# Deeper probability rings, value matmuls three steps behind the scores, and the outputs' normalisation on GpSimd

## The chip, the cores and the metric

One core of a Trainium2 chip. The metric is the device time of one execution in microseconds. Engines: TensorE (PE), VectorE (DVE), ScalarE (ACT), GpSimd (POOL) and SyncE (SP), which issues all the DMAs here. They run beside each other and wait on semaphores.

## The reference, cut to what matters

```python
x = x + 0.5 * ffn(layernorm(x))      # 2 shared experts + 8 routed ones, top 2
x = x + attention(layernorm(x))
x = x + 0.5 * ffn(layernorm(x))      # the same weights again
# x: [1, 2048, 128] float32
def attention(x):                    # 16 heads of 64
    k, v = split((x @ w_kv_down) @ w_kv_up);  q = x @ w_q
    att = softmax(where(causal, (q @ k.T) / 8, -inf))
    return (att @ v) @ w_out
```

All ten experts are computed densely and weighted.

## The kernel before, in words

Precision: matmuls run on a rounded format (float32r), so each factor that must be exact is split into a rounded part (`hi`) and the rest (`lo`), and products are built from two or three passes.

The attention takes the heads in eight pairs, a head A and a head B. One head is 40 steps. `head_steps` lists them: for each of four groups of 512 queries, all key tiles of 128 up to the diagonal (4, 8, 12 and 16 steps), so a group (a "unit" when counted with its head) ends at steps 3, 11, 23 and 39. All engines walk the same 80 steps of a pair in their own written order; what belongs to a finished unit is put some steps behind its end by the constants in L95. In a step:

- PE computes the scores of step n into `bank[n % 2]` (L1173 and L1174, on the diagonal also a mask by L1177). It may also project a piece of the next pair (L1099, L1104), and compute a chunk of the next head's row maxima (L1126). Then it does the value matmuls (`weigh`, L1196 to L1198) of step n - 2, which wait for that step's split.
- ACT takes the exponential of the bank twice: in full to `prob` (L652, two buffers) and rounded to `prob_hi` (L654, four buffers). Beside it, ACT rounds the other head's keys and queries (L603) in the first steps of head A, stages the projections in the first steps of head B (L603, L611, L616, L617), and copies a finished unit to `raw` (L642).
- DVE subtracts the two (`split_prob`, L910) to `prob_lo` (two buffers), reduces the chunks of maxima (L844 on the diagonal, with the mask added within the reduction, and L847), and serves finished units: reciprocal (L870), multiplication (`normalise`, L879), addition of an output projection (L887).
- POOL subtracts the rounded keys, queries (`split_lo`, L510) and values (L517) in the first steps of either head.
- SP moves a unit's row of sums to 64 partitions, gathers the inverses in DRAM and spreads them to 64 partitions (`spread_inverse`, L354, L356, L359). The duplicates of a head's keys and queries (L332, L333), row maxima and weights go in the same queue, each in its place in the written order.

A unit multiplied by its inverse sums stands in `oT`. In head B, when both heads' halves of a group are there, PE multiplies them with `wo_pair` (`out_project`, L1210) and DVE adds to `yT`. In the last pair `yT` goes back to the residual by transposes (L1221) and an addition (L893).

Memory is reused: in the attention the halves of FFN weight W1 hold queries, keys, values and the probability buffers, so W1 is loaded and split a second time for the second FFN. Six of ten `lo` halves of W2 stay (`w2_lo_kept`), four lie under head B's values and are made again. In the last pair SP loads W1 of experts 0 to 3 after it has spread unit 5 (L383 to L387), and POOL splits them (`split_w1`, a cast L479 and a subtraction L467) after all its work of the pair (L535 to L537).

Of the kernel before, what the change touches and what calls it, by code (L numbers as in the profile page):

```python
# [28 lines left out]
P = 128  # L29
# [18 lines left out]
def macaron_kernel(nc, x, w_kv_down, w_kv_up, w_q, w_out, rW, rb, W1, b1, W2, b2, sW1, sb1, sW2, sb2, out):  # L48
# [45 lines left out]

    WEIGH_LAG, COPY_LAG, INVERT_LAG, NORM_LAG, PROJECT_LAG, RETURN_LAG = 2, 3, 6, 12, 14, 16  # L95

    with ExitStack() as ctx:
        def sb(name, shape, dt=F32):
            return ctx.enter_context(nc.sbuf_tensor(name, shape, dt))

        def sem(name):
            return ctx.enter_context(nc.semaphore(name))
# [15 lines left out]
        V1 = TILES * (DH + 1)  # L118
        W2_KEPT = ALL - 2 * V1 // HID
        w2_lo_kept = sb("w2_lo_kept", [P, W2_KEPT, HT, P], F32R)  # L120
        v_B = sb("v_B", [P, 2 * V1], F32R)
# [66 lines left out]
        w_rows = [nc.dram_tensor(f"w_rows_{f}", [E, T], F32).ap() for f in range(2)]  # L188

        def w2_lo(e):  # L190
            if e < W2_KEPT:
                return w2_lo_kept[:, e, :, :]
            at = (e - W2_KEPT) * HID
            return v_B[:, at:at + HID].rearrange("p (h d) -> p h d", d=P)
# [71 lines left out]
        def _(sp):  # L266
# [16 lines left out]
            def load_w2(f, e):  # L283
                n = e if f == 0 else ALL + e - W2_KEPT
# [77 lines left out]
            def pair_body(p, first=False, last=False):  # L362
# [30 lines left out]
            for p in range(1, PAIRS - 1):  # L393
                pair_body(p)
            pair_body(PAIRS - 1, last=True)
            spread_inverse(PAIRS, -1)
            for e in range(T // HID, ALL):
                load_w1(1, e)
            for e in range(W2_KEPT, W2_KEPT + 2):
                load_w2(1, e)  # L400
            store_weights(1)
            for e in range(S, ALL):
                spread_weight(1, 0, e)
                if S + 2 <= e < S + 4:
                    load_w2(1, e - S - 2 + W2_KEPT + 2)
            spread_weights(1)
# [8 lines left out]
        def _(pool):  # L415
# [36 lines left out]

            def rstd(norm):
                for g in range(GROUPS):
# [15 lines left out]
            def lo_w2(f, e):  # L470
                pool.wait_ge(w2_loaded[e], 16 * f + 16)
                pool.wait_ge(w2_hi_ready, e + 1)
                pool.tensor_tensor(w2_lo(e), w2_raw(e), w2_hi[:, e, :, :].bitcast(F32),
                                   ALU.subtract).then_inc(w2_lo_ready, 1)
# [39 lines left out]
            def split_v_B(p, half):  # L514
# [19 lines left out]
            pair_body(PAIRS - 1, last=True)  # L534
            pool.wait_ge(pv_mm, 2 * NS * (PAIRS - 1) + NS + CR_PV)  # L535
            for e in range(T // HID):
                split_w1(e)  # L537
            rstd(2)
            pool.wait_ge(pv_mm, 2 * NS * PAIRS + CR_PV)
            for e in range(T // HID, ALL):  # L540
                split_w1(e)
                if e == T // HID:
                    second_choice(1)
            for e in range(W2_KEPT, ALL):
                lo_w2(1, e)
# [3 lines left out]
        def _(act):  # L549
# [94 lines left out]
            def pair_body(p, first=False, last=False):  # L644
                for n in range(2 * NS):
# [4 lines left out]
                    act.wait_ge(st_mm, 2 * NS * p + n + 1)  # L650
                    act.wait_ge(prob_split, 2 * NS * p + n - 2 + 1 + CR_PS)
                    act.activation(prob[:, n % 2, 0:width], bank[n % 2][:, 0:width], ACT.Exp, scale=SCALE)  # L652
                    act.wait_ge(pv_mm, 2 * NS * p + n - 4 + 1 + CR_PV)
                    act.activation(prob_hi[:, n % 4, 0:width], bank[n % 2][:, 0:width], ACT.Exp, scale=SCALE)\  # L654
                       .then_inc(exp_done, 1)
# [26 lines left out]
        def _(dve):  # L682
# [188 lines left out]

            def normalise(p, u):

                unit, g = UNITS * p + u, u % GROUPS
                lo, hi = HALF["AB"[u // GROUPS % 2]]
                dve.wait_ge(inv_spread, 16 * unit + 16)
                if not (isinstance(p, int) and p == 0) and 0 <= u < GROUPS:
                    dve.wait_ge(op_mm, GROUPS * (p - 1) + g + 1)
                dve.tensor_tensor(oT[lo:hi, g, :], raw[0:DH, u % 2, :], inv_all[u % 2][:], ALU.mult)\  # L879
                   .then_inc(normalised, 1)  # L880

            def add_projected(p, g):
# [21 lines left out]
            def split_prob(p, n):  # L904

                g, j = STEPS[n % NS]
                width = (GQ * g + GQ - max(GQ * g, j)) * P
                dve.wait_ge(exp_done, 2 * NS * p + n + 1 + CR_ST)
                dve.wait_ge(pv_mm, 2 * NS * p + n - 2 + 1 + CR_PV)
                dve.tensor_tensor(prob_lo[:, n % 2, 0:width], prob[:, n % 2, 0:width],  # L910
                                  prob_hi[:, n % 4, 0:width].bitcast(F32), ALU.subtract).then_inc(prob_split, 1)

# [9 lines left out]
            def pair_body(p, first=False, last=False):  # L922
                for n in range(2 * NS):
# [55 lines left out]
        def _(pe):  # L979
# [29 lines left out]
            def ffn(f):  # L1009
# [170 lines left out]
            def weigh(p, n):  # L1180
# [7 lines left out]
                if s == 0:  # L1188
# [99 lines left out]
```

## Time and profile before

| | |
|---|---|
| median of three runs | 1546.78 us (1546.32 to 1546.84) |
| profiled execution | 1542.45 us, its span 1540.7 us |
| PE busy | 1458.1 us |
| DVE busy | 1237.2 us |
| ACT busy | 1169.2 us |
| POOL busy | 279.2 us |
| granted TensorE clock, mean | 0.977 of 2.4 GHz |

In the trace the attention's score matmuls run from 305.5 us to 1274 us; before and after them stand the two FFNs. The end of a matmul is modelled, with its way through the array, so consecutive matmuls of the trace overlap, and PE counts as busy in short waits. "Idle before, released by" names the event that came last.

### The profile page before, as it was taken

Reading aid. Unit: us, or ns where it says so; the run is one execution under the profiler, and the core shown is the slowest. Engines: PE = TensorE matmul, PEld = TensorE weight load, DVE = VectorE, ACT = ScalarE, POOL = GpSimd, SP = SyncE. Lnnn points to the kernel's source line nnn. Section 1 sums busy time; section 2 is a strip of 40 time slices with the busy share of each in tenths; the row PEclk is TensorE's granted clock in tenths of the full one; section 3 lists DMA queues with packets and bytes.
Section 4 is the critical chain, followed back from the end, with each engine's and each line's share of the span. In section 5 each row is a group of like instructions: output and inputs, shape, how many; then the busy total and the mean of one; then the engine's idle time right before and its main releaser. Section 6 shows DMA issues by size and latency. Waiting matters only on the chain.

```text
span 1540.7 us, 22642 instructions
## 1 busy us (share of the span) xinstructions
PE 1458.1 (95%) x6716; PEld 1039.4 (67%) x6716; DVE 1237.2 (80%) x2477; ACT 1169.2 (76%) x2302; POOL 279.2 (18%) x233
## 2 busy tenths in 40 slices
PE   8999997899999999999999999999999996999998
PEld 6788885466656656666666665665666665788886
DVE  7977777697987988889789788798788876877776
ACT  5888884388778687787777867867878783888886
POOL 4400001432032030130221203203203022400000
PEclk8999999799999999999999999999999996999999
DMA  3411110110120110101101101012011010311111
GB/s 92 134 40 41 41 34 13 33 37 9 38 46 8 35 36 19 39 14 41 39 10 44 35 14 40 8 39 46 6 39 28 22 42 25 98 35 49 34 34 48
DMA packets 47941, 57.15 MB, mean 37 GB/s; under 512 B 14864, under 2 KB 30914, under 8 KB 45762
## 3 DMA queue, kind: packets, MB, share of 16 engines
q1 hardware_dynamic: 47840, 55.95, 14.0%
q8 instruction: 46, 0.75, 0.2%
q14 instruction: 55, 0.45, 0.1%
HBM read 37.32 MB, written 1.31 MB: 25 GB/s over the span
## 4 chain that ended last, share of the span: by engine, by line
PE 75%; DVE 8%; ACT 8%; issue 6%; DMA 3%; SPq 0%; POOL 0%; DVEq 0%; ACTq 0%; POOLq 0%
PE bank L1196 7%; PE bank L1126 6%; PE bank L1198 6%; PE bank L1197 6%; PE bank L1173 6%; PE bank L1174 6%; PE bank L1037 5%; PE bank L984 5%; PE bank L1038 5%; PE bank L1039 5%; PE bank L985 5%; PE bank L986 5%; PE bank L1099 4%; DMA sums<-raw 3%; DVE w_hi L910 2%
## 5 line engine op out<-in xcount | busy, mean ns | idle before, releaser
L652 ACT ACTIVATE hbuf<-bank 128x512 f32<-128x512 f32 (+3 forms) x640 | 343.0, 536 | 212.6 <-PE bank L1174 99.0
L910 DVE TENSOR_TENSOR w_hi<-hbuf,w_hi 128x512 fp32r<-128x512 f32 (+3 forms) x640 | 423.6, 663 | 96.2 <-ACT w_hi L654 55.4
L654 ACT ACTIVATE w_hi<-bank 128x512 fp32r<-128x512 f32 (+3 forms) x640 | 340.8, 532 | 0.0
L847 DVE TENSOR_REDUCE max_part<-bank 128x1 f32<-128x512 f32 x384 | 261.4, 685 | 23.7 <-PE bank L1126 20.5
L574 ACT ACTIVATE hbuf<-bank,b1T 128x512 f32<-128x512 f32 x320 | 225.1, 703 | 57.9 <-PE bank L986 47.6
L799 DVE TENSOR_TENSOR q_rows_B<-hbuf,q_cross_B 128x512 fp32r<-128x512 f32 x160 | 115.5, 729 | 52.2 <-ACT q_cross_B L576 51.7
L844 DVE CUSTOM_DVE_ANT_0 bank<-bank,mask_qk 128x128 f32<-128x128 f32 (+3 forms) x256 | 125.4, 493 | 32.5 <-PE bank L1126 32.0
L799 DVE TENSOR_TENSOR k_rows_B<-hbuf,k_cross_B 128x512 fp32r<-128x512 f32 x160 | 116.0, 735 | 43.9 <-ACT k_cross_B L576 43.8
L1196 PE MATMUL bank<-w_hi,w_lo 128*65 128x512 f32 (+1 forms) x320 | 127.4, 398 | 18.9 <-DVE w_hi L910 17.8
L1126 PE MATMUL bank<-w_lo,w_hi 65*128 65x512 f32 (+2 forms) x320 | 138.4, 446 | 2.3 <-DVE max_part L847 1.6
L1173 PE MATMUL bank<-w_hi,w_lo 67*128 67x512 f32 (+1 forms) x320 | 125.1, 391 | 9.9 <-ACT w_hi L654 5.8
L1196 PE MATMUL bank<-w_hi,v_B 128*65 128x512 f32 (+1 forms) x320 | 121.7, 380 | 8.6 <-DVE w_hi L910 8.4
L1173 PE MATMUL bank<-q_rows_B,k_rows_B 128*128 128x512 f32 (+1 forms) x320 | 127.1, 397 | 1.7 <-ACT w_hi L654 0.7
L984 PE MATMUL bank<-xnT_hi,w_hi 128*128 (+1 forms) x320 | 128.1, 400 | 0.5 <-ACT q_cross_B L576 0.5
L985 PE MATMUL bank<-xnT_lo,w_hi 128*128 (+1 forms) x320 | 127.1, 397 | 0.0
L986 PE MATMUL bank<-xnT_hi,w_lo 128*128 (+1 forms) x320 | 126.3, 395 | 0.0
L1126 PE MATMUL bank<-k_rows_B,q_rows_B 128*128 128x512 f32 (+2 forms) x320 | 121.5, 380 | 1.0
L1174 PE MATMUL bank<-xnT_hi,xnT_lo 128*128 128x512 f32 (+1 forms) x320 | 118.0, 369 | 0.0
L1174 PE MATMUL bank<-q_cross_B,k_cross_B 128*128 128x512 f32 (+1 forms) x320 | 116.8, 365 | 0.0
L1198 PE MATMUL bank<-w_hi,w_lo 128*65 128x512 f32 (+1 forms) x320 | 115.5, 361 | 0.0
L1197 PE MATMUL bank<-w_hi,w_lo 128*65 128x512 f32 (+1 forms) x320 | 115.4, 361 | 0.0
L1197 PE MATMUL bank<-w_hi,v_B 128*65 128x512 f32 (+1 forms) x320 | 114.9, 359 | 0.0
(155 smaller groups left out, 2916.0 us busy)
## 6 DMA issues: line engine op xcount, KB each, us to landing
qk_stage<-w_rows SPq DMA_DIRECT2D x64, 256.0 KB, 3.2
qk_stage<-in_L_ffn_W SPq DMA_DIRECT2D x28, 256.0 KB, 2.9
xnT_lo<-w_lo SPq DMA_DIRECT2D x8, 512.0 KB, 4.9
xnT_hi<-w_hi SPq DMA_DIRECT2D x8, 512.0 KB, 6.5
w_lo<-inv_row SPq DMA_DIRECT2D x32, 128.0 KB, 2.8
k_cross_B<-k_rows_B SPq DMA_DIRECT2D x8, 512.0 KB, 4.4
q_cross_B<-q_rows_B SPq DMA_DIRECT2D x8, 512.0 KB, 6.5
gate<-inv_row SPq DMA_DIRECT2D x32, 128.0 KB, 2.8
```

Of the source, the lines that this page charges most:

```text
L574: act.activation(hbuf[:, e % 2 * HT + ht, :], bank[ht][:], ACT.Gelu, bias=b1T[:, e, ht:ht + 1])
L652: act.activation(prob[:, n % 2, 0:width], bank[n % 2][:, 0:width], ACT.Exp, scale=SCALE)
L654: act.activation(prob_hi[:, n % 4, 0:width], bank[n % 2][:, 0:width], ACT.Exp, scale=SCALE)\
L799: dve.tensor_tensor(h_lo[e % 2][:, ht, :], hbuf[:, e % 2 * HT + ht, :], h_hi[e % 2][:, ht, :].bitcast(F32), ALU.subtract).then_inc(h_split, 1)
L847: dve.reduce_max(max_part[:, i, part:part + 1], src, axis=AX.X).then_inc(mx_read, 1)
L910: dve.tensor_tensor(prob_lo[:, n % 2, 0:width], prob[:, n % 2, 0:width], prob_hi[:, n % 4, 0:width].bitcast(F32), ALU.subtract).then_inc(p ...
L1126: pe.matmul(dst[:, 0:width], q_rows[h][rows, i * P:(i + 1) * P], k_rows[h][rows, part * BANK:part * BANK + width], start=True, stop=True). ...
L1173: pe.matmul(dst[:, 0:width], k_rows[h][rows, keys], q_rows[h][rows, queries], start=True, stop=False)
L1174: ins = pe.matmul(dst[:, 0:width], k_cross[h][:, keys], q_cross[h][:, queries], start=False, stop=not diagonal)
L1196: pe.matmul(dst, hi, prob_hi[:, n % 4, cols], start=j == 0, stop=False)
L1197: pe.matmul(dst, lo, prob_hi[:, n % 4, cols], start=False, stop=False)
L1198: pe.matmul(dst, hi, prob_lo[:, n % 2, cols], start=False, stop=j == GQ * g + GQ - 1).then_inc(pv_mm, 1)
```

## The change

- The value matmuls run three steps behind the scores instead of two. Copy, inversion and projection of a unit move one step back too; the return of a group in the last pair stays at 16.
- Rings: `prob_hi` six buffers (before four), `prob_lo` four (two), `prob` three (two). Two buffers of each of the first two lie in `w2_lo`, so all ten `lo` halves of W2 are loaded and made again for the second FFN (six more than before). The third `prob` buffer lies on the last four tiles of the residual, which go to DRAM ahead of the first pair and back after the last.
- `normalise` leaves DVE's order (L942 to L944, L967) and enters POOL's: of each pair, unit 7 of the pair before and units 0 to 2 after the value splits, units 3 to 6 after the next head A's splits. In the last pair POOL splits W1 of experts 0 and 1 after unit 3 and of experts 2 and 3 after unit 4.

The mask in the reductions (L844) is the same in both kernels; no line of the diff touches it. The core of the diff:

```diff
-    WEIGH_LAG, COPY_LAG, INVERT_LAG, NORM_LAG, PROJECT_LAG, RETURN_LAG = 2, 3, 6, 12, 14, 16
+    WEIGH_LAG, COPY_LAG, INVERT_LAG, NORM_LAG, PROJECT_LAG, RETURN_LAG = 3, 4, 7, 13, 15, 16
+    HI_RING, LO_RING, PROB_RING = 6, 4, 3
...
-        prob_hi = w1_hi_flat[:, T:2 * T].rearrange("p (r c) -> p r c", c=BANK)
-        prob_lo = w1_hi_flat[:, 2 * T:2 * T + 2 * BANK].rearrange("p (r c) -> p r c", c=BANK)
+        w1_slots = w1_hi_flat[:, T:2 * T + 2 * BANK].rearrange("p (r c) -> p r c", c=BANK)
+        w2_slots = w2_lo_own[:].rearrange("p e h d -> p e (h d)")
+        prob_hi = [w1_slots[:, i, :] for i in range(4)] + [w2_slots[:, i, :] for i in range(2)]
+        prob_lo = [w1_slots[:, 4 + i, :] for i in range(2)] + [w2_slots[:, 2 + i, :] for i in range(2)]
...
-        prob = hbuf[:, 0:2, :]
+        prob = [hbuf[:, i, :] for i in range(2)] + [resid[:, TILES - GQ:TILES, :].rearrange("p a c -> p (a c)")]
...
@@ sync: pair_body
             load_wpair(0)
+            sp.wait_ge(ffn_added, GROUPS)
+            sp.dma_start(resid_rest, resid[:, TILES - GQ:TILES, :]).then_inc(resid_stored, 16)
...
                 if last:
                     sp.wait_ge(lo_ready, PIECES * 2 * PAIRS)
                     sp.wait_ge(hi_ready, PIECES * 2 * PAIRS)
+                    for e in range(2):
+                        load_w2(1, e)
                     for e in range(T // HID):
                         load_w1(1, e)
                 spread_inverse(p, 6)
...
             pair_body(PAIRS - 1, last=True)
+            sp.wait_ge(prob_split, 2 * NS * PAIRS + CR_PS)
+            sp.dma_start(resid[:, TILES - GQ:TILES, :], resid_rest).then_inc(resid_loaded, 16)
             spread_inverse(PAIRS, -1)
             for e in range(T // HID, ALL):
                 load_w1(1, e)
-            for e in range(W2_KEPT, W2_KEPT + 2):
-                load_w2(1, e)
-            store_weights(1)
-            for e in range(S, ALL):
+                load_w2(1, e - 2)
+                if e == 5:
+                    store_weights(1)
+                if e >= 5:
+                    spread_weight(1, 0, e - 3)
+            for e in range(ALL - 3, ALL):
+                if e >= ALL - 2:
+                    load_w2(1, e)
                 spread_weight(1, 0, e)
...
@@ gpsimd
+            def normalise(p, u):
+
+                unit, g = UNITS * p + u, u % GROUPS
+                lo, hi = HALF["AB"[u // GROUPS % 2]]
+                pool.wait_ge(inv_spread, 16 * unit + 16)
+                if p > 0 and 0 <= u < GROUPS:
+                    pool.wait_ge(op_mm, GROUPS * (p - 1) + g + 1)
+                pool.tensor_tensor(oT[lo:hi, g, :], raw[0:DH, u % 2, :], inv_all[u % 2][:], ALU.mult)\
+                    .then_inc(normalised, 1)
+                pool.wait_ge(normalised, unit + 1 + CR_O)
+
             def pair_body(p, last=False):
                 for m in range(PIECES):
                     split_lo("B", 2 * p + 1, m, p)
                 for half in range(len(V_SLOTS)):
                     split_v_B(p, half)
+                for u in range(-1 if p > 0 else 0, GROUPS - 1):
+                    normalise(p, u)
                 if not last:
                     for m in range(PIECES):
                         split_lo("A", 2 * p + 2, m, p + 1)
+                for u in range(GROUPS - 1, UNITS - 1):
+                    normalise(p, u)
+                    if last and u < UNITS - 3:
+                        if u == GROUPS - 1:
+                            pool.wait_ge(pv_mm, 2 * NS * p + NS + CR_PV)
+                        for e in range(2 * (u - GROUPS + 1), 2 * (u - GROUPS + 1) + 2):
+                            split_w1(e)
+                        pool.wait_ge(w1_lo_ready, ALL + 2 * (u - GROUPS + 2))
...
@@ vector: pair_body
-                    u = unit_ended(n - NORM_LAG)
-                    if u is not None and not (first and u < 0):
-                        normalise(p, u)
```

## Rows read from the trace of the kernel before

**Rows 1.** The page, part 1: busy us (share of the span), instructions.
```profile
PE 1458.1 (95%) x6716; PEld 1039.4 (67%) x6716; DVE 1237.2 (80%) x2477; ACT 1169.2 (76%) x2302; POOL 279.2 (18%) x233
```
**Rows 2.** Windows, one pair: us, busy PE PEld DVE ACT POOL (instructions), clock, DMA.
```profile
796.60:815.20 18.60, 16.76 (x82) 10.26 (x81) 14.47 (x31) 17.40 (x38) 11.92 (x9) 1.00 0.07 20
815.20:851.74 36.54, 35.07 (x164) 24.00 (x162) 35.04 (x75) 26.33 (x53) 1.32 (x2) 1.00 0.19 42
...
854.80:879.20 24.40, 24.39 (x129) 16.97 (x130) 14.37 (x35) 20.98 (x50) 10.80 (x8) 1.00 0.06 17
879.20:916.00 36.80, 35.91 (x165) 24.26 (x164) 35.60 (x74) 26.16 (x52) 0.00 (x0) 1.00 0.15 33
```
**Rows 3.** Waits, head A's steps 12 to 36: us in total, times, longest.
```profile
PEld bank L1196 <- DVE w_hi L910: 3.1, 4, 1.3
...
DVE inv_sums L870 <- DMA sums<-raw: 1.2, 1, 1.2
```
**Rows 4.** Waits, head B's steps 12 to 36.
```profile
PEld bank L1196 <- DVE w_hi L910: 1.7, 3, 0.7
```
**Rows 5.** Windows of L879 alone: DVE's multiplications in these two stages.
```profile
815.20:851.74 36.54, 2.71 (x4) 1.00 0.19 42
879.20:916.00 36.80, 2.74 (x4) 1.00 0.15 33
```
**Rows 6.** Windows of L910 alone: DVE's splits in steps 0 to 11.
```profile
796.60:815.20 18.60, 9.87 (x12) 1.00 0.07 20
854.80:879.20 24.40, 7.32 (x12) 1.00 0.06 17
```
**Rows 7.** Groups by form, DVE, 830 to 855 (POOL idle): busy us, mean ns.
```profile
L910 DVE TENSOR_TENSOR w_hi<-hbuf,w_hi 128x512 fp32r<-128x512 f32 x15 | 10.2, 682 | 0.3 <-ACT w_hi L654 0.2
...
L910 DVE TENSOR_TENSOR w_hi<-hbuf,w_hi 128x384 fp32r<-128x384 f32 x2 | 1.1, 558 | 0.1
L910 DVE TENSOR_TENSOR w_hi<-hbuf,w_hi 128x256 fp32r<-128x256 f32 x2 | 0.8, 422 | 0.4 <-PE bank L1198 0.4
...
L910 DVE TENSOR_TENSOR w_hi<-hbuf,w_hi 128x128 fp32r<-128x128 f32 x2 | 0.6, 284 | 0.3 <-PE bank L1198 0.3
```
**Rows 8.** Groups by form, POOL, head A's steps 0 to 11.
```profile
L510 POOL TENSOR_TENSOR k_cross_B<-qk_stage,k_rows_B 64x512 fp32r<-64x512 f32 x4 | 5.3, 1318 | 51.0 <-ACT k_rows_B L603 51.0
L510 POOL TENSOR_TENSOR q_cross_B<-qk_stage,q_rows_B 64x512 fp32r<-64x512 f32 x4 | 5.3, 1314 | 1.2 <-ACT q_rows_B L603 1.1
L517 POOL TENSOR_TENSOR v_B<-hbuf,v_B 128x512 fp32r<-128x512 f32 x1 | 1.5, 1515 | 1.2 <-ACT v_B L634 1.2
```
**Rows 9.** Timeline, last pair's head B: start us, us, instruction.
```profile
1257.04 1.29 POOL L467 TENSOR_TENSOR w_lo<-qk_stage,w_hi 128x512 fp32r<-128x512 f32 x1
1257.10 1.78 DVE L910 TENSOR_TENSOR w_hi<-hbuf,w_hi 128x512 fp32r<-128x512 f32 x1 [0.61 <-ACT w_hi L654]
```
**Rows 10.** Timeline, last pair's head B around step 17.
```profile
1245.12 1.02 PE L1210 MATMUL bank<-hbuf,wo_pair 128*128 128x512 f32 x2
1245.21 0.19 DVE L870 RECIPROCAL inv_sums<-sums 64x8 f32<-64x8 f32 x1
...
1247.65 0.98 SPq L281 DMA_DIRECT2D qk_stage<-in_L_ffn_sW  x2
...
1251.15 0.61 POOL L479 CAST w_hi<-qk_stage 128x512 fp32r<-128x512 f32 x1 [63.83 <-DMA qk_stage<-in_L_ffn_sW]
```
**Rows 11.** Windows, start of the second FFN (columns as in rows 2).
```profile
1302.00:1308.00 6.00, 6.00 (x16) 4.84 (x17) 4.42 (x15) 3.80 (x6) 1.25 (x1) 0.50 0.00 0
1308.00:1314.00 6.00, 5.85 (x24) 3.94 (x23) 4.94 (x8) 6.00 (x11) 5.84 (x5) 0.99 0.14 35
```
**Rows 12.** Second FFN's first group: a wait (1308 to 1350) and two timeline rows.
```profile
PE bank L1037 <- DVE k_rows_B L799: 1.7, 1, 1.7
...
1327.41 1.30 SPq L300 DMA_DIRECT2D qk_stage<-w_rows  x3
...
1332.41 0.39 PE L1037 MATMUL bank<-k_cross_B,w_hi 128*128 128x512 f32 x1
```

More of the change, by code:

```diff
@@ L118, in macaron_kernel @@
         V1 = TILES * (DH + 1)
-        W2_KEPT = ALL - 2 * V1 // HID
-        w2_lo_kept = sb("w2_lo_kept", [P, W2_KEPT, HT, P], F32R)
+        W2_OWN = ALL - 2 * V1 // HID
+        w2_lo_own = sb("w2_lo_own", [P, W2_OWN, HT, P], F32R)
         v_B = sb("v_B", [P, 2 * V1], F32R)
@@ L188, in macaron_kernel @@
         w_rows = [nc.dram_tensor(f"w_rows_{f}", [E, T], F32).ap() for f in range(2)]
+        resid_rest = nc.dram_tensor("resid_rest", [P, GQ, P], F32).ap()
         def w2_lo(e):
-            if e < W2_KEPT:
-                return w2_lo_kept[:, e, :, :]
-            at = (e - W2_KEPT) * HID
+            if e < W2_OWN:
+                return w2_lo_own[:, e, :, :]
+            at = (e - W2_OWN) * HID
             return v_B[:, at:at + HID].rearrange("p (h d) -> p h d", d=P)
@@ L283, in load_w2 @@
             def load_w2(f, e):
-                n = e if f == 0 else ALL + e - W2_KEPT
+                n = f * ALL + e
                 if n >= 2:
@@ L451, in _, with rstd @@
             pool.tensor_copy(ident_b[:], ident[:]).then_inc(consts_ready, 1)
-            def rstd(norm):
-                for g in range(GROUPS):
+            def rstd(norm, groups=range(GROUPS)):
+                for g in groups:
                     tiles = slice(g * GQ, g * GQ + GQ)
@@ L471, in lo_w2 @@
                 pool.wait_ge(w2_loaded[e], 16 * f + 16)
-                pool.wait_ge(w2_hi_ready, e + 1)
+                if f == 0:
+                    pool.wait_ge(w2_hi_ready, e + 1)
                 pool.tensor_tensor(w2_lo(e), w2_raw(e), w2_hi[:, e, :, :].bitcast(F32),
@@ L534, in _ @@
             pair_body(PAIRS - 1, last=True)
[L535 to L538, printed above, removed]
+            rstd(2, range(GROUPS - 1))
+            pool.wait_ge(rstd_ready, 3 * GROUPS - 1)
+            normalise(PAIRS, -1)
+            rstd(2, [GROUPS - 1])
             pool.wait_ge(pv_mm, 2 * NS * PAIRS + CR_PV)
+            lo_w2(1, 0)
             for e in range(T // HID, ALL):
@@ L543, in _ @@
                     second_choice(1)
-            for e in range(W2_KEPT, ALL):
+                lo_w2(1, e - T // HID + 1)
+            for e in range(ALL - T // HID + 1, ALL):
                 lo_w2(1, e)
@@ L650, in pair_body @@
                     act.wait_ge(st_mm, 2 * NS * p + n + 1)
[L651 to L654, printed above, removed]
+                    if first and n == 2:
+                        act.wait_ge(resid_stored, 16)
+                        act.wait_ge(xn_ready, 2 * GROUPS)
+                    act.wait_ge(prob_split, 2 * NS * p + n - PROB_RING + 1 + CR_PS)
+                    act.activation(prob[(2 * NS * p + n) % PROB_RING][:, 0:width], bank[n % 2][:, 0:width], ACT.Exp, scale=SCALE)
+                    act.wait_ge(pv_mm, 2 * NS * p + n - HI_RING + 1 + CR_PV)
+                    act.activation(prob_hi[(2 * NS * p + n) % HI_RING][:, 0:width], bank[n % 2][:, 0:width], ACT.Exp, scale=SCALE)\
                        .then_inc(exp_done, 1)
@@ L870, in invert @@
                 dve.reciprocal(inv_sums[:, u % 2, :], sums[:, u % 2, :]).then_inc(inverted, 1)
[L872 to L880, printed above, removed]
             def add_projected(p, g):
@@ L908, in split_prob @@
                 dve.wait_ge(exp_done, 2 * NS * p + n + 1 + CR_ST)
-                dve.wait_ge(pv_mm, 2 * NS * p + n - 2 + 1 + CR_PV)
-                dve.tensor_tensor(prob_lo[:, n % 2, 0:width], prob[:, n % 2, 0:width],
-                                  prob_hi[:, n % 4, 0:width].bitcast(F32), ALU.subtract).then_inc(prob_split, 1)
+                n += 2 * NS * p
+                dve.wait_ge(pv_mm, n - LO_RING + 1 + CR_PV)
+                dve.tensor_tensor(prob_lo[n % LO_RING][:, 0:width], prob[n % PROB_RING][:, 0:width],
+                                  prob_hi[n % HI_RING][:, 0:width].bitcast(F32), ALU.subtract).then_inc(prob_split, 1)
             for g in range(GROUPS):
@@ L966, in _ @@
             apply(2, 2)
-            normalise(PAIRS, -1)
             add_projected(PAIRS - 1, GROUPS - 1)
+            dve.wait_ge(resid_loaded, 16)
             return_group(GROUPS - 1)
@@ L1195, in weigh @@
                 hi, lo = v_hi_one[h][:, j, :], v_lo_0[h][:, j, :]
-                pe.matmul(dst, hi, prob_hi[:, n % 4, cols], start=j == 0, stop=False)
-                pe.matmul(dst, lo, prob_hi[:, n % 4, cols], start=False, stop=False)
-                pe.matmul(dst, hi, prob_lo[:, n % 2, cols], start=False,
+                n += 2 * NS * p
+                pe.matmul(dst, hi, prob_hi[n % HI_RING][:, cols], start=j == 0, stop=False)
+                pe.matmul(dst, lo, prob_hi[n % HI_RING][:, cols], start=False, stop=False)
+                pe.matmul(dst, hi, prob_lo[n % LO_RING][:, cols], start=False,
                           stop=j == GQ * g + GQ - 1).then_inc(pv_mm, 1)
```

8 lines of the change are left out of this document (3 added, 5 removed).

## The prediction

> **What bounds the kernel now.** I read the page first: TensorE (PE) shows 95% busy and VectorE (DVE) 80% [rows 1], but a PE busy by modelled ends can still wait, and the change works mainly in the attention part, eight pairs of heads. So the second view was one pair in the middle, cut into stages by the first score matmul of a step [rows 2]. Head A's steps 0 to 11 take 18.60 us with ScalarE (ACT) busy 17.40: ACT limits there, since it also rounds keys, queries and values. Head A's steps 12 to 36 take 36.54 us with DVE busy 35.04; head B's take 36.80 with DVE busy 35.60. Head B's steps 0 to 11 are full of PE's projections: PE 24.39 of 24.40. The change touches what DVE does, so it can act in the two DVE stages, 73.34 us of each pair.
>
> Third, the waits of these two stages. PE's weight load for the value matmul waits for the probability split (L910) for 3.1 us in head A [rows 3] and 1.7 us in head B [rows 4]: 4.8 us per pair is about all that PE can win, over 7.5 pairs (seven whole ones and head A of the last, whose head B has neither maxima nor projections) 36 us. DVE itself idles 36.54 - 35.04 = 1.50 and 36.80 - 35.60 = 1.20 us there, of which 1.2 us is one wait of the reciprocal for its sums [rows 3]. So DVE is the bound and latency adds a little: a deeper lag can win only DVE's 2.7 us of idling; the rest must come out of DVE's work.
>
> **Lag and rings.** The value matmuls of a step come after the scores three steps on instead of two, so PE forgives one step (1.4 us) of a late split; the copies, inversions and projections move by the same step. The rings (six, four and three buffers) let ACT and DVE run as far. No matmul is added. ACT's stage gains nothing: ACT has the same instructions. Bounds per pair: 0 (DVE stays behind anyway) to 2.7 us. I take 1.8 and leave 0.9, since the sums' wait does not go away: SyncE (SP) still sends them behind the duplicates, which wait for the last projection.
>
> **Normalise on GpSimd (POOL).** DVE loses eight multiplications per pair, 2.71 + 2.74 = 5.45 us [rows 5]. POOL does the same shape (64x512, two SBUF inputs) in 1.31 to 1.32 us [rows 8] and has time for it: it is empty in the second stages but for 1.32 us [rows 2]. What it costs is DVE's time. The splits of steps 0 to 11 show it: twelve splits without POOL beside them would take 6 x 0.682 + 2 x 0.558 + 2 x 0.422 + 2 x 0.284 = 6.62 us [rows 7]. They take 9.87 in head A and 7.32 in head B [rows 6], with nine and eight POOL subtractions beside them (4 + 4 + 1 in rows 8; head B has eight of the same): 0.36 and 0.09 us lost per POOL instruction, at DVE shares of 0.78 and 0.59 [rows 2]. A straight line through both gives 0.62 at the new place's 0.96. The lower end is 0 (the multiplication falls beside two reductions, which read PSUM); the upper is the worst row: a split of 1.78 us beginning 0.06 us after a POOL subtraction of 1.29 [rows 9], 1.1 us over the clean 0.68. I take 0.5, between the nearer row and the line. Eight cost DVE 4.0 us, so the move wins 5.45 - 4.0 = 1.45 us per pair (bounds -3.35 and +5.45).
>
> The page "SBUF — State Buffer" of the Trainium skill, section "Who interferes with whom", speaks against this edit: a DVE instruction with two SBUF inputs and a GpSimd instruction that reads SBUF exclude each other, whichever starts first, and the second blocks to the end. The trace agrees in kind: the 1.78 us split ends 1.29 + 0.68 us less 0.13 after POOL began. By the rule alone a multiplication always met by a split at its start would take the upper price, and the move would lose 3.35 us per pair instead of winning 1.45.
>
> Sum per pair: 1.8 + 1.45 = 3.25 us; over 7.5 pairs 24.4 us off.
>
> **The last pair.** Here POOL's queue gains an order that it lacked. After the multiplication of unit 3 POOL splits the next FFN's W1 of experts 0 and 1, and only then multiplies unit 4, which PE's first output projection of head B awaits at step 18. W1 is loaded by SP after it has spread the sums of unit 5, which needs the reciprocal of step 18. Before, that projection and that reciprocal stand at the same moment (1245.12 and 1245.21), the loads go out at 1247.65 and POOL's first cast begins at 1251.15, 5.9 us after the reciprocal [rows 10]. Before, nobody waited for POOL there. Now PE does: 5.9 us; two W2 loads put ahead, 1.0 (their issues, as the two in rows 10) to 3.5 (a whole landing, 1247.65 to 1251.15), say 1.5; two casts and two subtractions, 2 x (0.61 + 1.29) = 3.8 [rows 9, 10]; one multiplication, 1.3 [rows 8]. Together 12.5 us of an idle PE, once (12 to 14.5). Queued behind the waiting matmul are all later scores, so ACT and DVE run dry too. PE comes back from a hole at a lower clock: after the idle stretches ahead of the second FFN it is busy 6.00 of 6 us from 1302 at 0.50 (1.2 GHz), and has 0.99 (2.4 GHz) only from 1308 [rows 11]. Six busy us at half speed lose 3; I add 3 (0 to 4).
>
> **Smaller terms, each once.** In the last pair adding a projection and returning it now fall in the same step; PE's transposes wait for that addition twice, I estimate each at a DVE instruction of 0.7 us: 1.4 (0 to 4). The residual tiles that lend the third ring slot go to DRAM and back on SP's queue: the way out goes before head A's duplicates, early in the first pair, the way back while PE still drains; nothing (0 to 1). In the second FFN six more W2 halves are loaded and subtracted, for ten experts instead of four. The loads wait behind the weights' store, so expert 6's W1 comes after the 1327.41 issue. With 3.5 to land, cast, subtraction and expert 3's W2 subtraction (0.61 + 1.29 + 1.29) it is 1334.1, against a second layer that runs at 1332.41: 1.7 late [rows 12]. POOL is quiet before, which gives back about the 1.7 us that PE waits today for splits slowed by POOL [rows 12], but its chain comes later; I take 2 (-2 to 7).
>
> **Sum.** 24.4 - (12.5 + 3 + 1.4 + 2) = 5.5 us off. The profiled execution took 1542.45 us (span 1540.7 and 1.75 around it), the median of the three timed runs 1546.78, 4.33 more. 1542.45 - 5.5 + 4.33 = 1541.3, so 1541.
>
> **Rivals.** *POOL's blocking costs more than it takes off* (slower). It decides in the two DVE stages: the move and lag give (1.8 + 5.45 - 8w) x 7.5 against 18.9 lost, which is even at w = 0.59 us per multiplication. At w = 0.8 the gain is 6.4 us, 12.5 us slower: 1559; at the upper end of 1.1 it is 1577. For it: the straight line lies at 0.62, and the W1 splits show 1.1. Against: on the mean of a stage in rows 6 POOL cost 0.36 at most, and a DVE queue of two reductions in a row hides it. The rule of the SBUF page named above belongs here.
> *PE becomes the bound*: blocking is small, the lag hides every late split, and 4.8 us per pair go: 36 - 18.9 = 17.1 off, 1530. For it: PE's own stalls are only these; against: DVE busy 0.96 before.
> *The stall of the last pair isn't there* because the loads come early or PE gets there late: 24.4 - 3.4 = 21 off, 1526. Against: queue order in the code, which no timing changes.
> The mask is untouched by the diff, so from a fused mask I count nothing.
>
> **Chances.** The forecast 0.36 (own range 1533 to 1549), POOL's price 0.32, PE bound 0.20, no last stall 0.12. Under 0.2% (3.1 us) this kernel can't be told from no change. Of the forecast 0.6 lies below 1543.7, of the fast rivals nearly all: 0.22 + 0.19 + 0.10, about 0.5 faster; 0.1 of the forecast and the near part of POOL's price make 0.18 the same; 0.32 slower. Range 1523 to 1562: it takes in both fast rivals and POOL's price up to 0.84.
>
> **What would show it.** Right: the same two stages at about 70 us instead of 73.3, DVE without L879 but its splits longer where POOL multiplies, the first stages unchanged (18.6 and 24.4), and one hole of 12 to 14 us in PE at step 18 of the last head, ended by POOL, with the clock at 0.5 after it. Wrong: no such hole; or splits that grew by over 5 us per pair; or the first stages moving.

## The result and the profile after: slower by 0.4%

The changed kernel takes 1551.43 us (median of ten runs, 1549.26 to 1554.38), the kernel before beside it 1546.81 (ten runs, 1542.08 to 1548.34): a ratio of 1.0039 (95% interval 1.0026 to 1.0051), slower by 0.39%. I had said 1541 and faster.

The page's part 1 of the changed kernel shows POOL with 93 us more than in [rows 1] and DVE with only 17 less:

```profile
PE 1455.1 (94%) x6716; PEld 1052.2 (68%) x6716; DVE 1220.0 (79%) x2413; ACT 1168.6 (75%) x2302; POOL 371.8 (24%) x303
```

Windows of the same pair as [rows 2], with the same columns (both heads, steps 0 to 11 and 12 to 36):

```profile
794.37:812.81 18.44, 15.51 (x82) 10.24 (x80) 13.53 (x31) 17.28 (x36) 11.55 (x9) 1.00 0.08 20
812.81:847.73 34.92, 34.53 (x162) 24.24 (x161) 34.51 (x71) 26.50 (x52) 7.08 (x6) 1.00 0.19 44
...
850.80:875.09 24.29, 24.29 (x129) 16.90 (x129) 14.79 (x35) 20.93 (x50) 11.94 (x9) 1.00 0.03 7
875.09:911.24 36.15, 35.71 (x164) 24.26 (x163) 34.42 (x70) 26.11 (x52) 4.15 (x3) 1.00 0.18 41
```

The first stages stayed, as forecast. The two DVE stages take 34.92 + 36.15 = 71.07 us. The windows of [rows 2] are rounded, and head A's reaches 0.19 us beyond the first score of step 37. Cut at the scores themselves, as all later windows are, the same stages of the kernel before are

```profile
815.22:851.55 36.33, 34.86 (x162) 23.82 (x161) 34.86 (x74) 26.12 (x53) 1.30 (x2) 1.00 0.19 43
...
879.17:915.95 36.78, 35.89 (x165) 24.24 (x164) 35.58 (x74) 26.11 (x52) 0.00 (x0) 1.00 0.15 33
```

which is 73.11 us: 2.04 won where 3.25 was forecast. The splits alone (L945), in the two windows of the changed kernel:

```profile
812.81:847.73 34.92, 18.65 (x26) 1.00 0.19 44
...
875.09:911.24 36.15, 17.46 (x25) 1.00 0.18 41
```

The waits of these two stages, first head A's, then head B's. PE's wait for the split [rows 3, 4] is not among the longer ones any more; PE's max chunk (L1157), which needs a bank that DVE has read (of three in head A, of two in head B), has the longest of PE's waits for DVE now:

```profile
PEld bank L1157 <- DVE max_part L891: 0.6, 1, 0.6
...
DVE inv_sums L914 <- DMA sums<-raw: 0.4, 1, 0.4
```

```profile
PEld bank L1157 <- DVE max_part L891: 1.4, 3, 0.6
...
PEld bank L1157 <- DVE max_part L888: 0.8, 1, 0.8
```

The timeline of the last head shows the hole (start us, us, instruction, in brackets the idle time before it and what ended it). It answers to [rows 10]:

```profile
1235.29 0.19 DVE L914 RECIPROCAL inv_sums<-sums 64x8 f32<-64x8 f32 x1
...
1237.74 1.06 SPq L297 DMA_DIRECT2D qk_stage<-in_L_ffn_sW  x2
1238.85 0.98 SPq L290 DMA_DIRECT2D qk_stage<-in_L_ffn_sW  x2
1243.23 0.61 POOL L497 CAST w_hi<-qk_stage 128x512 fp32r<-128x512 f32 x1 [14.55 <-DMA qk_stage<-in_L_ffn_sW]
...
1245.13 0.61 POOL L497 CAST w_hi<-qk_stage 128x512 fp32r<-128x512 f32 x1
...
1247.15 1.26 POOL L546 TENSOR_TENSOR hbuf<-raw,w_lo 64x512 f32<-64x512 f32 x1
...
1248.46 2.07 PE L1242 MATMUL bank<-hbuf,wo_pair 128*128 128x512 f32 x2 [13.23 <-POOL hbuf L546]
```

PE stands for 13.23 us; the windows over it show the clock (the number before the last two) at 0.50, the 1.2 GHz level, in the idle window and in the next, where PE is busy 5.54 of 6 us, and at 0.98 (2.4 GHz) after it:

```profile
1242.00:1248.00 6.00, 0.00 (x0) 0.00 (x0) 0.00 (x0) 0.00 (x0) 4.53 (x5) 0.50 0.28 92
1248.00:1254.00 6.00, 5.54 (x13) 3.26 (x13) 1.13 (x2) 1.09 (x2) 5.38 (x6) 0.50 0.14 44
1254.00:1260.00 6.00, 6.00 (x34) 4.25 (x34) 3.03 (x7) 4.39 (x11) 0.00 (x0) 0.98 0.00 0
```

And in the second FFN's first group (waits, 1307 to 1350) PE waits for expert 3's W2 half, whose subtraction stands on POOL behind the cast of expert 6's W1:

```profile
POOL w_hi L497 <- DMA qk_stage<-in_L_ffn_W: 18.1, 3, 16.9
...
PE bank L1068 <- POOL w_lo_own L491: 4.0, 1, 4.0
```

**How the kernels are compared below.** What lies ahead of head 0's first score is almost the same code in all kernels, and yet it ended anywhere between 302.46 and 310.66 us. So beside the whole times I compare four stretches of the profiled executions, cut at the starts of PE's matmuls: from the first score of head 0 to that of head 15 (15 heads, 7.5 pairs); head 15 to its last score; from there to the second FFN's first matmul; from that to the last matmul of the FFN's first layer. How well a stretch repeats shows in lag_rings_only and lag_rings_again, which are one kernel (0.5 us apart in heads 0 to 14, 0.3 in the FFN), and in after and w1_after_unit5, whose heads 0 to 14 are the same code (1.0). The two ends of the first stretch are timeline rows, of before, after, and of lag_rings_only (below):

```profile
305.49 0.76 PE L1173 MATMUL bank<-w_hi,w_lo 67*128 67x512 f32 x1 [3.42 <-DMA w_hi<-max_lo]
...
1225.44 0.47 PE L1173 MATMUL bank<-q_rows_B,k_rows_B 128*128 128x512 f32 x1
```

```profile
310.60 0.77 PE L1204 MATMUL bank<-w_hi,w_lo 67*128 67x512 f32 x1 [3.42 <-DMA w_hi<-max_lo]
...
1215.49 0.42 PE L1204 MATMUL bank<-q_rows_B,k_rows_B 128*128 128x512 f32 x1
```

```profile
302.46 0.77 PE L1197 MATMUL bank<-w_hi,w_lo 67*128 67x512 f32 x1 [3.42 <-DMA w_hi<-max_lo]
...
1199.03 0.47 PE L1197 MATMUL bank<-q_rows_B,k_rows_B 128*128 128x512 f32 x1
```

| kernel | heads 0-14 | head 15 | to FFN | FFN | median us | ratio to before |
|---|---|---|---|---|---|---|
| before | 919.9 | 48.4 | 28.6 | 223.2 | | |
| after | 904.9 | 61.1 | 30.4 | 227.7 | 1551.43 | 1.0039 [1.0026, 1.0051] |
| w1_after_unit5 | 905.9 | 45.9 | 30.4 | 228.5 | 1535.56 | 0.9940 [0.9927, 0.9953] |
| lag_rings_only | 896.6 | 45.9 | 30.3 | 227.8 | 1524.88 | 0.9874 [0.9860, 0.9888] |
| lag_rings_again | 896.1 | 46.0 | 30.3 | 228.1 | 1524.00 | 0.9873 [0.9851, 0.9895] |
| pool_only | 920.7 | 49.7 | 28.7 | 223.2 | 1547.50 | 1.0007 [0.9998, 1.0017] |
| max_ring3 | 900.9 | 60.2 | 30.4 | 229.0 | 1547.28 | 1.0010 [0.9999, 1.0020] |
| pool_memset | 889.4 | 45.7 | 30.4 | 228.3 | 1519.90 | 0.9822 [0.9809, 0.9835] |
| pool_twice | 938.9 | 46.6 | 30.4 | 228.7 | 1566.07 | 1.0123 [1.0108, 1.0138] |
| weigh_lag2 | 923.6 | 48.3 | 30.3 | 228.1 | 1556.12 | 1.0062 [1.0050, 1.0074] |
| lag3_old_rings | 990.7 | 50.5 | 30.6 | 222.1 | 1619.70 | 1.0492 [1.0469, 1.0515] |
| lag_rings_ffn | 896.1 | 45.7 | 31.2 | 224.7 | 1525.14 | 0.9853 [0.9839, 0.9867] |
| best | 893.8 | 45.9 | 31.3 | 224.7 | 1520.89 | 0.9848 [0.9826, 0.9869] |

(The median of before was 1546.27, 1545.97 and 1544.74 beside the first four, the next four and the last three experiments.) From before to after the stretches change by -15.0, +12.7, +1.8 and +4.5: +4.0, against +4.6 in the medians.

### The profile page after: what moved, and what is told of

Same layout as the page of the kernel before. It is cut to its first block, busy times and chain, and to the rows that moved or that the text cites. A ratio compares the mean times of both kernels' runs of the same rounds, so it can differ in the third digit from the quotient of the medians.

```text
span 1549.7 us, 22693 instructions
## 1 busy us (share of the span) xinstructions
PE 1455.1 (94%) x6716; PEld 1052.2 (68%) x6716; DVE 1220.0 (79%) x2413; ACT 1168.6 (75%) x2302; POOL 371.8 (24%) x303
## 4 chain that ended last, share of the span: by engine, by line
PE 70%; DVE 13%; issue 6%; ACT 5%; DMA 3%; POOL 1%; SPq 1%; DVEq 0%; ACTq 0%; POOLq 0%
PE bank L1157 6%; PE bank L1228 5%; PE bank L1230 5%; PE bank L1229 5%; PE bank L1204 5%; PE bank L1205 5%; PE bank L1068 5%; PE bank L1016 5%; PE bank L1070 5%; PE bank L1017 5%; PE bank L1069 5%; PE bank L1018 5%; DVE max_part L891 4%; PE bank L1130 4%; DVE w_hi L945 3%
## 5 line engine op out<-in xcount | busy, mean ns | idle before, releaser
L696 ACT ACTIVATE hbuf<-bank 128x512 f32<-128x512 f32 (+3 forms) x427 | 228.7, 536 | 147.5 <-PE bank L1205 89.2
L698 ACT ACTIVATE w_hi<-bank 128x512 fp32r<-128x512 f32 (+3 forms) x428 | 227.4, 531 | 0.0
L696 ACT ACTIVATE resid<-bank 128x512 f32<-128x512 f32 (+1 forms) x213 | 113.8, 534 | 64.3 <-PE bank L1205 36.6
L1157 PE MATMUL bank<-w_lo,w_hi 65*128 65x512 f32 (+2 forms) x320 | 140.4, 454 | 6.2 <-DVE max_part L891 3.5
L945 DVE TENSOR_TENSOR w_hi<-hbuf,w_hi 128x512 fp32r<-128x512 f32 x161 | 117.4, 729 | 35.2 <-ACT w_hi L698 33.9
L1157 PE MATMUL bank<-k_rows_B,q_rows_B 128*128 128x512 f32 (+2 forms) x320 | 123.0, 384 | 4.2 <-DVE max_part L888 2.0
L546 POOL TENSOR_TENSOR hbuf<-raw,w_lo 64x512 f32<-64x512 f32 x32 | 43.7, 1364 | 314.9 <-DMA w_lo<-inv_row 225.5
L617 ACT ACTIVATE k_cross_B<-bank,b1T 128x512 fp32r<-128x512 f32 x160 | 113.5, 710 | 0.0
L617 ACT ACTIVATE q_cross_B<-bank,b1T 128x512 fp32r<-128x512 f32 x160 | 112.9, 706 | 0.0
L698 ACT ACTIVATE w_lo_own<-bank 128x512 fp32r<-128x512 f32 x212 | 112.2, 529 | 0.0
```

What stands on the lines that cost most here:

```text
L617: act.activation(h_hi[e % 2][:, ht, :], bank[ht][:], ACT.Gelu, bias=b1T[:, e, ht:ht + 1]).then_inc(gelu_done, 1)
L696: act.activation(prob[(2 * NS * p + n) % PROB_RING][:, 0:width], bank[n % 2][:, 0:width], ACT.Exp, scale=SCALE)
L698: act.activation(prob_hi[(2 * NS * p + n) % HI_RING][:, 0:width], bank[n % 2][:, 0:width], ACT.Exp, scale=SCALE)\
L1157: pe.matmul(dst[:, 0:width], q_rows[h][rows, i * P:(i + 1) * P], k_rows[h][rows, part * BANK:part * BANK + width], start=True, stop=True). ...
```

## The experiments

From the two traces alone I first held that the lag had failed: L1157's waits looked like the reason that a third step is of no use, and the multiplications on POOL seemed to have won what was forecast. The first four expectations are written from that theory.

**w1_after_unit5** (the hole)

```
-                    if last and u < UNITS - 3:
...
+                    if last and u == UNITS - 3:
+                        pool.wait_ge(pv_mm, 2 * NS * p + NS + CR_PV)
+                        for e in range(T // HID):
+                            split_w1(e)
```

> The changed kernel, but in the last pair GpSimd multiplies units 3, 4 and 5 before it splits the W1 of experts 0 to 3. Theory (the hole in the last head is GpSimd's order alone and costs what the last head grew by, 12.7 us): TensorE's 13.2 us wait at the first output projection of the last head goes, the last head takes about 48 to 50 us instead of 61.1, and the time is 1551.4 - 12 = about 1539. Rival (the loads and splits only move, and the second FFN starts later by what the hole gives back): 1548 to 1551.

1535.56 us, and head 15 takes 45.9 us instead of 61.1, less than the 48 to 50 that I expected. The hole is POOL's order alone, it cost 15.2 us in its stretch, and at most 0.8 of that came back later (the FFN's stretch).

**lag_rings_only** (lag and rings without POOL)

```
@@ pair_body of POOL @@
-                for u in range(-1 if p > 0 else 0, GROUPS - 1):
-                    normalise(p, u)
...
@@ pair_body of DVE @@
+                    u = unit_ended(n - NORM_LAG)
+                    if u is not None and not (first and u < 0):
+                        normalise(p, u)
```

> The changed kernel with the eight multiplications per pair left on VectorE (13 steps behind), so the deeper rings, the third step of lag and the second FFN's ten W2 halves alone; no hole, since GpSimd's order at the end is that of before. Theory (the third step of lag wins about 0.5 us per pair, because TensorE waits for a bank of the maxima): 0.5 x 7.5 = 4 off, 4.5 + 1.8 at the second FFN and the return on: about 1549. The prediction's own terms (1.8 x 7.5 = 13.5 off, 3.4 on): 1537.

1524.88 us: my theory is refuted. Lag and rings win 919.9 - 896.6 = 23.3 us in 7.5 pairs, 3.1 per pair, and the 9.3 us by which w1_after_unit5 is behind are what the move to POOL costs. The same pair's windows, steps 12 to 36 and 37 to 39 of head A, then of head B:

```profile
800.59:835.23 34.64, 34.48 (x163) 24.25 (x161) 33.79 (x73) 26.02 (x52) 1.40 (x2) 1.00 0.20 45
835.23:838.49 3.26, 3.21 (x19) 2.00 (x18) 2.76 (x7) 2.46 (x7) 0.00 (x0) 1.00 0.02 5
...
862.83:898.43 35.60, 35.36 (x165) 24.36 (x164) 34.39 (x73) 26.07 (x52) 0.00 (x0) 1.00 0.18 41
```

PE is busy 34.48 of 34.64 and 35.36 of 35.60, DVE 33.79 and 34.39: with the third step PE is the fuller of the two. (Busy PE includes short waits; how much DVE still holds it up is measured by pool_memset below.) The splits (L934) and, in a second fence, the multiplications (L902) in these windows:

```profile
800.59:835.23 34.64, 16.11 (x26) 1.00 0.20 45
...
862.83:898.43 35.60, 15.74 (x25) 1.00 0.18 41
```

```profile
800.59:835.23 34.64, 2.04 (x3) 1.00 0.20 45
835.23:838.49 3.26, 0.68 (x1) 1.00 0.02 5
```

Only three of a head's four multiplications still lie in its DVE stage; the fourth slid past step 37, where DVE is idle 0.50 of 3.26 us even with it.

**pool_only** (the move without lag and rings)

```
 WEIGH_LAG, COPY_LAG, INVERT_LAG, NORM_LAG, PROJECT_LAG, RETURN_LAG = 2, 3, 6, 12, 14, 16
@@ pair_body of DVE @@
-                        normalise(p, u)
@@ pair_body of POOL @@
+                    normalise(p, u)
```

> The kernel before, with lag and rings as they were, and only the multiplications moved to GpSimd (W1 of the last pair split after unit 5). Theory (a multiplication on GpSimd costs VectorE 0.5 us in its splits, so the move wins 1.45 us per pair): 1546.8 - 11 = about 1536. Rival (the move pays only with the lag, since a split held up by GpSimd reaches TensorE at once at two steps): 1545 to 1550.

1547.5 us, no change. The pair's two windows, a wait in head A's, and a wait of all heads 0 to 14 (310.05 to 1230.75):

```profile
818.79:855.24 36.45, 34.95 (x163) 23.99 (x162) 34.28 (x70) 26.01 (x53) 7.01 (x6) 1.00 0.19 42
...
882.89:919.34 36.45, 35.78 (x164) 24.31 (x163) 34.82 (x71) 26.08 (x52) 4.42 (x3) 1.00 0.15 33
```

```profile
DVE inv_sums L890 <- DMA sums<-raw: 1.7, 1, 1.7
...
PEld bank L1216 <- POOL hbuf L528: 6.1, 7, 0.9
```

Its splits (L920) in these windows:

```profile
818.79:855.24 36.45, 18.30 (x26) 1.00 0.19 42
...
882.89:919.34 36.45, 18.04 (x25) 1.00 0.15 33
```

DVE's busy time falls from 70.44 (34.86 + 35.58) to 69.10, by 1.34 where I had 1.45, and the time does not follow: DVE waits 1.7 us for the sums instead of 1.2 [rows 3], and once in each of seven pairs PE waits 0.9 us for POOL's product at the projection. Over heads 0 to 14 PE's weight load waits 39.9 us for the splits instead of 52.6, so the move did give PE something, and the new wait takes part of it back. Heads 0 to 13 win 1.8 us (861.8 to 860.0); head 14, the last pair's head A, loses 2.5 (58.2 to 60.7), and there DVE waits 2.8 us for the sums.

**max_ring3** (a third bank for the maxima in head B)

```
...
+            if h == "A" and not (isinstance(n, int) and n == 0) and c >= LATE:
+                c -= LATE
+                return (4, 5, 6)[c % 3], LATE + (c - 2 if c >= 3 else min(c - 1, 0))
...
```

> The changed kernel with a third bank for the maxima of head A's rows from chunk 16 on (head B's steps 15 to 34). Theory (TensorE, in order, is held at the max chunk by the two banks, and this is what makes the third step of lag useless): the 1.1 us of waits at the max chunk in head B's steps 12 to 36 go, 7 pairs x 1.1 = 8 off: about 1543. Rival (VectorE is the bound there at 0.96 busy and the wait moves to the probability split or the scores): 1549 to 1551.

1547.28 us, and heads 0 to 14 take 900.9 instead of 904.9: 4.0 us in seven head Bs, half of the expected 8 (LATE is 16, and chunk 18 waits until the projections have left the bank). The wait at the max chunk is real, and a part of it stays: 0.8 + 0.7 us in the same stage of head B, after 1.4 + 0.8.

**pool_memset and pool_twice** (the price of POOL's reads, none and double)

```
-                pool.tensor_tensor(oT[lo:hi, g, :], raw[0:DH, u % 2, :], inv_all[u % 2][:], ALU.mult)\
-                    .then_inc(normalised, 1)
+                pool.memset(oT[lo:hi, g, :], 0.5).then_inc(normalised, 1)
```

> w1_after_unit5 with GpSimd's multiplication replaced by a memset of the same 64x512 output: the outputs are not multiplied by their inverse sums at all, and GpSimd reads nothing there. All waits and orders stay. Theory (the multiplication costs through GpSimd's reads, which hold up VectorE's splits by 0.6 us each): the splits fall back to the 27.5 us per pair of lag_rings_only, TensorE bounds both stages, and the time is that of lag_rings_only less up to 1 us per pair: 1517 to 1525. Rival (what costs is that the output comes later to the projection, or something else in the order): near w1_after_unit5, 1531 to 1537.

```
+                pool.tensor_tensor(oT[lo:hi, g, :], raw[0:DH, u % 2, :], inv_all[u % 2][:], ALU.mult)\
+                    .then_inc(pool_step, 1)
+                pool.wait_ge(pool_step, 8 + E + unit + 1)
                 pool.tensor_tensor(oT[lo:hi, g, :], raw[0:DH, u % 2, :], inv_all[u % 2][:], ALU.mult)\
```

> w1_after_unit5 with each multiplication done twice on GpSimd, one after the other. Theory (each holds VectorE for 0.6 us and VectorE or what waits for its splits is the bound): eight more per pair, 8 x 0.6 x 7.5 = 36 at most on 1535.6; with part of it hidden in the stages bound by ScalarE and TensorE, 1555 to 1572. Rival (the blocked time is hidden and the price is a latency that is paid once): under 1545.

1519.9 and 1566.07 us, both in the range of the theory of the reads; only pool_memset shows it. Over 60 multiplications in heads 0 to 14, POOL's cost 905.9 - 889.4 = 16.5 us of time, 0.27 each; the second set 938.9 - 905.9 = 33.0, 0.55 each; DVE doing them itself (lag_rings_only) 896.6 - 889.4 = 7.2, 0.12 each. The splits of pool_memset in the two stages are as short as without POOL, 32.04 us against 31.85 (the 27.5 of the expectation stands in no view):

```profile
804.42:838.54 34.12, 16.19 (x26) 1.00 0.20 45
...
866.16:901.18 35.02, 15.85 (x25) 1.00 0.18 42
```

What PE waits for is told by its waits for DVE over heads 0 to 14: at the max chunk for the two reductions, of pool_memset, then lag_rings_only, then w1_after_unit5:

```profile
PEld bank L1155 <- DVE max_part L889: 4.9, 14, 0.5
PEld bank L1155 <- DVE max_part L886: 3.6, 11, 0.7
...
PEld bank L1150 <- DVE max_part L870: 14.5, 36, 0.6
PEld bank L1150 <- DVE max_part L867: 3.8, 18, 0.5
...
PEld bank L1156 <- DVE max_part L890: 16.2, 34, 1.2
PEld bank L1156 <- DVE max_part L887: 10.1, 21, 1.1
```

That is 8.5, 18.3 and 26.3 us: steps of 9.8 and 8.0, where the time has 7.2 and 9.3. For the split itself PE waits 2 us or less in all three, and in w1_after_unit5 no wait of PE for POOL's product is listed.

pool_twice is no clean price of the reads. In its pair the two stages are 3.0 us longer than those of w1_after_unit5 (74.42 against 71.43), but the splits grew by only 1.9 (19.52 + 18.82 against 19.04 + 17.41), and over heads 0 to 14 PE waits for the second product, which is the latency of the rival:

```profile
PEld bank L1244 <- POOL hbuf L549: 12.1, 7, 1.7
```

**weigh_lag2 and lag3_old_rings** (rings without the lag, lag without the rings)

```
-    WEIGH_LAG, COPY_LAG, INVERT_LAG, NORM_LAG, PROJECT_LAG, RETURN_LAG = 3, 4, 7, 13, 15, 16
+    WEIGH_LAG, COPY_LAG, INVERT_LAG, NORM_LAG, PROJECT_LAG, RETURN_LAG = 2, 4, 7, 13, 15, 16
```

> lag_rings_only with the value matmuls two steps behind the scores as before; the deeper rings, the later copies, inversions, multiplications and projections stay. Theory (the third step lets TensorE forgive a late split, and that is most of the gain): 10 to 18 of the 21 us come back, 1535 to 1543. Rival (the deeper rings and the later reciprocal give the gain): 1525 to 1529.

> The kernel before with the six lags of the changed one (3, 4, 7, 13, 15, 16) and nothing else: rings of four, two and two, multiplications on VectorE, W2 halves kept. Theory (the lag needs the rings: with two buffers a split must wait for the value matmuls two steps back, which now come after the next scores): most of the 21 us is lost, 1538 to 1548. Rival (the lag alone gives the gain, the rings lend buffers for nothing): 1521 to 1527.

1556.12 and 1619.7 us. Both theories have the direction and neither the size: without the third step (the other five lags stay late) everything is lost and 3.7 us more in heads 0 to 14; with the third step and the old rings those heads take 71 us longer than before. Waits of the second in head B's steps 12 to 36:

```profile
ACT hbuf L652 <- DVE w_hi L910: 11.2, 15, 1.5
DVE w_hi L910 <- PE bank L1198: 6.6, 11, 1.7
```

The split waits for a free buffer until PE has weighed an older step, which PE now does later: the lag is paid with buffers, or it turns into this wait.

**lag_rings_ffn, lag_rings_again and best** (towards a faster version)

```
             lo_w2(1, 0)
+            lo_w2(1, 1)
             for e in range(T // HID, ALL):
                 split_w1(e)
...
-                lo_w2(1, e - T // HID + 1)
+                if e != 6:
+                    lo_w2(1, {4: 2, 5: 3, 7: 6, 8: 7, 9: 8}[e])
```

> lag_rings_only with the second FFN's start mended: the W2 halves of experts 4 and 5, which no ring covers, are kept instead of loaded again, and GpSimd subtracts W2 of expert 3 before it splits the W1 of expert 6, which comes behind the store of the weights. Theory (the 4.5 us that the second FFN grew by are TensorE's wait for expert 3's W2 half): 1524.9 - 4 = 1521. Rival (contention or the clock makes it longer): 1524 to 1526.

W2 of experts 4 and 5 is also no longer loaded again. The second FFN takes 224.7 us instead of 227.8, and 0.9 of the 3.1 is lost ahead of it; the whole time, 1525.14, lies in the rival's range and does not tell the rest (2.2 us) from the start's own spread.

> lag_rings_only once more, beside the next kernel: 1522 to 1528.

```
+                    for u in range(-1, UNITS):
+                        ended = NS * (u // GROUPS) + UNIT_LAST[u % GROUPS]
+                        if n == ended + {1: 27, 2: 19, 3: 12}.get(u, NORM_LAG) and not (first and u < 0):
+                            normalise(p, u)
```

> lag_rings_ffn with the third bank for the maxima of max_ring3, and head A's multiplications of units 1, 2 and 3 placed in steps 38 of head A, 2 and 11 of head B, where VectorE has idle time, instead of 24, 36 and 12 steps on. Theory: pool_memset shows that no multiplication at all is worth 0.95 us per pair against lag_rings_only; a part of this, 0.3 to 0.5, and 0.3 for the max bank, so 4 to 6 off lag_rings_ffn: 1518 to 1522. Rival (TensorE is the bound there and nothing is left): 1523 to 1526.

1524.0 and 1520.89 us. best keeps the multiplications on DVE at steps with room, has the third max bank and the mended FFN, and is 1.5% faster than before, some 2% faster than the change. It ran beside lag_rings_again, not beside the changed kernel. Its ratio, 0.9848, is not told from that of lag_rings_ffn, 0.9853. By stretches it wins 2.3 us against lag_rings_again in heads 0 to 14, and 2.4 in the FFN with the way to it.

## Why the prediction was wrong

**The step that failed** is "the move wins 5.45 - 4.0 = 1.45 us per pair". Measured, it loses (905.9 - 896.6) / 7.5 = 1.24. My own terms against what single edits did:

| term | forecast us | measured us | from |
|---|---|---|---|
| lag and rings, heads 0 to 14 | -13.5 | -23.3 | lag_rings_only - before |
| multiplications on POOL, heads 0 to 14 | -10.9 | +9.3 | w1_after_unit5 - lag_rings_only |
| last head's hole with the clock | +15.5 | +15.2 | after - w1_after_unit5 |
| return lag | +1.4 | +1.8 | stretch to the FFN |
| second FFN | +2 | +4.5 | last stretch |
| head 15 without the hole | not counted | -2.5 | w1_after_unit5 - before |

The measured terms sum to 5.0, and the one difference left is that after's heads 0 to 14 took 1.0 less than w1_after_unit5's. Two errors of opposite sign hid each other: the trace of the changed kernel shows only their sum, 2.0 us per pair won (15.0 / 7.5), and that looked like a lag that won too little.

*The price was there, its exchange rate was not.* Splits in the two stages grew from 31.85 (16.11 + 15.74, lag_rings_only) to 36.11 (18.65 + 17.46), by 0.61 us for each of the seven multiplications that lie there, where I took 0.5 and the straight line had said 0.62 (0.66 in w1_after_unit5). By my formula the move would still win 5.45 - 8 x 0.61 = 0.57 per pair. What broke is that DVE time was set equal to time. With lag and rings in place a multiplication on DVE costs 0.12 us of time, for 0.68 of DVE's: two of eight fall outside the DVE stages, and PE waits for DVE only part of the time. On POOL it costs 0.27. So there was only 7.2 us to win by taking all sixty away, not 41 (5.45 x 7.5). I had also added the two gains as if each stood alone: the move by itself wins 1.8 us in heads 0 to 13 (pool_only), and on top of lag and rings it loses 7.7 there (840.5 to 848.2). The rows show what POOL takes (timeline of the changed kernel, from step 35 of head A): the split stands longer while POOL multiplies, and PE then waits not for the split but for DVE's work behind it, here 0.23 us for `max_q`.

```profile
844.89 1.28 POOL L546 TENSOR_TENSOR hbuf<-raw,w_lo 64x512 f32<-64x512 f32 x1 [14.07 <-issue]
845.53 1.20 DVE L945 TENSOR_TENSOR w_lo_own<-hbuf,w_hi 128x512 fp32r<-128x512 f32 x1
...
846.65 0.21 DVE L895 TENSOR_REDUCE max_q<-max_part 128x16 f32<-128x64 f32 x1
...
846.91 0.28 PE L1163 MATMUL bank<-ident,max_q 128*16 128x128 f32 x1 [0.23 <-DVE max_q L895]
```

In head A all four lie in the stage instead of three: 2.04 us leave DVE and 18.65 - 16.11 = 2.54 come, and the stage is 0.28 longer. In head B DVE's work does not grow (34.42 against 34.39) and the stage is 0.55 longer; there, as I read it, the reductions queue behind a held split, and PE waits 1.4 + 0.8 us at the max chunk where lag_rings_only has 1.4 + 0.2. max_ring3's 4.0 us (0.57 per head B) support that; that it is the whole of it isn't shown.

*The rival was named with the right mechanism and the wrong break-even.* "POOL's blocking costs more than it takes off" set the point at 0.59 us with the same formula; the formula itself does not hold. Even at the 0.66 us of w1_after_unit5 it would let the move alone win 5.45 - 8 x 0.66 = 0.17 per pair, and 1.24 are lost. In pool_only the splits grew by (18.30 + 18.04 - 31.85) / 7 = 0.64 us each, for which it gives 2.5 us won in 7.5 pairs; none were, but there the seven whole pairs go its way, and the last one and PE's wait for POOL's product, which no term had, take it back.

*Lag: right sign, too small.* The bound of 2.7 us was DVE's idle time, and 3.1 were won per pair, 2.87 of them in these two stages (73.11 to 70.24). Idle fell only from 2.67 (73.11 - 70.44) to 2.06 (34.64 - 33.79 and 35.60 - 34.39); the other part is DVE's work in the stages, 70.44 to 68.18, of which 1.36 are the two multiplications that one step carried past step 37; where the other 0.9 went is not traced. I had moved NORM_LAG in the code and left its instructions in the stage. The rival "PE becomes the bound" came near for lag and rings alone: PE waits 1.9 us in heads 0 to 14 for the splits, after 52.6, but 3.1 us per pair were won and not its 4.8.

*The hole* came as worked out, 13.2 us of idle PE (12.5), released by POOL, then a 6 us window at 0.50, as in [rows 11]. *The return lag* goes with the lags and not with the rings: lag3_old_rings, which has the six lags alone, takes 30.6 us to the FFN, pool_only 28.7. *The second FFN* was mis-sized: the wait for expert 3's half is 4.0 us, not 1.7.

## What to carry to other kernels

Before moving work off a busy engine, find out what time a cut in that work buys: a run without the work (as pool_memset) shows the ceiling, here 7 us and not 41. Work moved to another engine can hold up the engine that it left; what counts then is who waits for the instructions behind the one held up. Two gains that were each worked out against the old kernel need not add up: the first can take away the wait that the second was to shorten. A deeper pipeline needs lag and buffers together, and with either missing it was slower here.

## What the runs showed of the hardware

A GpSimd memset of 64x512 leaves DVE's two-input splits alone (16.19 and 15.85 us against 16.11 and 15.74), a multiplication of the same output adds 0.61 us each (0.66 in w1_after_unit5). That agrees with the Trainium skill, "SBUF — State Buffer", section "Who interferes with whom": two SBUF inputs on DVE contend with a GpSimd instruction that reads SBUF, not with one that only writes it. That page of the Trainium skill has the second comer wait to the end; in the rows above the split began 0.64 us after POOL, 0.64 before POOL's end, and took 0.52 more than its 0.68, so 0.12 less than that rule would give.

Ahead of head 0 one kernel took 7.8 us more in one execution than in another (302.46 in lag_rings_only, 310.23 in lag_rings_again), which is more than the change itself: without stretches cut from the traces the FFN's 3.1 us could not have been told. The granted clock of the first two windows of 20 us was 0.96 and 0.95 in the first execution, 0.81 and 0.84 in the second; how much of the 7.8 us is due to that is not worked out here.
